# Nine instead of eight of a turn's 64 edge tiles get their source rows by one-hot products in a two-model graph kernel

## What was changed

Tile 55, the last of quad 13, leaves the gathers and becomes the first tile of the first batch of products, which is then 5 tiles (640 edges) wide; the second stays 4 wide. GpSimd issues 55 gathers in a turn. Each of the 49 blocks of the first batch is compared with 640 edges and used by five products, in PSUM banks 2 to 6. The sums of quad 13 wait for three gathers and for the moved tile. The source numbers of a batch are loaded from one flat stretch. Buffers are resized: the second block buffer shares one allocation with `p2_piece`.

```diff
+HOT_TILES = (range(NGQ * TQ - 1, (NGQ + 1) * TQ), range((NGQ + 1) * TQ, QR * TQ))
+HOT_FROM = HOT_TILES[0][0]
+MOVES = sum(len(tiles) for tiles in HOT_TILES)
+HOT_EDGES = MOVES * P
+HOT_WIDE = len(HOT_TILES[0]) * P
+def hot_edges(h):
+    return slice((HOT_TILES[h][0] - HOT_FROM) * P, (HOT_TILES[h][-1] + 1 - HOT_FROM) * P)
+def move_before(h, j):
+    return j if h else j - len(HOT_TILES[1]) if j < len(HOT_TILES[1]) else j - MOVES
...
-    k.src_rows = sb("src_rows", [P, HOT, QE], I16)
+    k.src_rows = sb("src_rows", [P, HOT_EDGES], I16)
...
-    k.hot_blocks = (view([BATCH, QE], BF16), k.hot_more)
+    k.hot_blocks = (view([BATCH, HOT_WIDE], BF16), k.hot_more)
...
+    def tiles(self, q):
+        return [t for t in range(q * TQ, (q + 1) * TQ) if not self.hot or t < HOT_FROM]
+    def landed(self, eng, it, q):
+        count = 16 * len(self.tiles(q))
+        eng.wait_ge(self.ring[q], it * count + count)
...
-                for t in range(quads[0] * TQ, (quads[-1] + 1) * TQ):
-                    pool.indirect_dma_start(k.gathered[:, t, :], None, k.gather_tab,
-                                            bass.IndirectOffsetOnAxis(ap=k.src_stage[:, t:t + 1], axis=0))\
-                        .then_inc(ring[t // TQ], 16)
+                for q in quads:
+                    for t in self.tiles(q):
+                        pool.indirect_dma_start(k.gathered[:, t, :], None, k.gather_tab,
+                                                bass.IndirectOffsetOnAxis(ap=k.src_stage[:, t:t + 1], axis=0))\
+                            .then_inc(ring[q], 16)
...
-                for j in range(TQ):
+                for j in range(len(HOT_TILES[h])):
                     if block == 0:
-                        pe.wait_ge(self.rows_moved, nth((it * HOT + h) * TQ + j - TQ))
+                        pe.wait_ge(self.rows_moved, nth(it * MOVES + move_before(h, j)))
                     ins = pe.matmul(k.bank[2 + j][:, 0:NS * D], k.hot_blocks[i % 2][:, b, j * P:(j + 1) * P],
...
-                pe.wait_ge(self.ring[q], it * (16 * TQ) + 16 * TQ)
-            else:
-                pe.wait_ge(self.rows_moved, nth((it * HOT + q - NGQ) * TQ + TQ - 1))
+                self.landed(pe, it, q)
+            if self.hot and (q + 1) * TQ > HOT_FROM:
+                pe.wait_ge(self.rows_moved, nth(it * MOVES + (q + 1) * TQ - 1 - HOT_FROM))
...
-                ins = dve.tensor_scalar(k.hot_blocks[i % 2][:, b, :], k.src_rows[:, h, :], k.node_cols[:, block:block + 1],
-                                        None, ALU.is_equal)
+                ins = dve.tensor_scalar(k.hot_blocks[i % 2][:, b, 0:len(HOT_TILES[h]) * P], k.src_rows[:, hot_edges(h)],
+                                        k.node_cols[:, block:block + 1], None, ALU.is_equal)
...
-            for j in range(TQ):
+            for j, t in enumerate(HOT_TILES[h]):
                 parts = k.bank[2 + j][:, 0:NS * D].rearrange("p (s d) -> p d s", s=NS)
-                dve.tensor_reduce(k.gathered[:, (NGQ + h) * TQ + j, :], parts, AX.X, ALU.add).then_inc(self.rows_moved, 1)
+                dve.tensor_reduce(k.gathered[:, t, :], parts, AX.X, ALU.add).then_inc(self.rows_moved, 1)
```

More of the change, by code:

```diff
@@ L114, in allocate @@
     k.node_cols = sb("node_cols", [P, NB])
-    k.hot_more = sb("hot_more", [P, BATCH, QE], BF16)
-    k.src_rows = sb("src_rows", [P, HOT, QE], I16)
+    k.src_rows = sb("src_rows", [P, HOT_EDGES], I16)
     k.node_of_row = sb("node_of_row", [P, 1])
@@ L129, in allocate @@
     k.biased = k.nfT[:, 0:NB * D].rearrange("p (b d) -> p b d", b=NB)
-    k.p2_piece = sb("p2_piece", [P, 2, TG, NS, D], BF16)
+    pieces = sb("pieces", [P, BATCH * QE + 2 * TG * NS * D], BF16)
+    k.hot_more = pieces[:, 0:BATCH * HOT_WIDE].rearrange("p (b e) -> p b e", b=BATCH)
+    k.late_more = pieces[:, 0:BATCH * QE].rearrange("p (b e) -> p b e", b=BATCH)
+    k.p2_piece = pieces[:, BATCH * QE:].rearrange("p (a t s d) -> p a t s d", a=2, t=TG, s=NS)
     k.gathered = sb("gathered", [P, TR, D])
@@ L137, in allocate @@
     k.rel_clip = sb("rel_clip", [QB, 2, QE], BF16)
-    far = sb("far", [P, 2, QE])
-    k.rel_far = far[0:QB, :, :]
-    k.src_land = far[:, :, :].bitcast(I32)
+    far = sb("far", [P, HOT_EDGES])
+    k.rel_far = far[0:QB, 0:2 * QE].rearrange("p (b e) -> p b e", b=2)
+    k.src_land = far[:, :].bitcast(I32)
     k.base_q = sb("base_q", [QB, 2])
@@ L171, in allocate @@
     FW = DE * EP // P
-    work = sb("work", [P, 9232])
+    work = sb("work", [P, 9664])
     k.edge_raw = work[:, 0:FW]
@@ L198, in allocate @@
     k.pass_onehot = view([2, TQ, W])
-    k.hot_blocks = (view([BATCH, QE], BF16), k.hot_more)
-    k.late_blocks = (k.hot_more[:, :, 0:LATE_EDGES], k.rows[:, :, :].rearrange("p b d -> p (b d)")[:, 0:BATCH * LATE_EDGES // 2]
+    k.hot_blocks = (view([BATCH, HOT_WIDE], BF16), k.hot_more)
+    k.late_blocks = (k.late_more[:, :, 0:LATE_EDGES], k.rows[:, :, :].rearrange("p b d -> p (b d)")[:, 0:BATCH * LATE_EDGES // 2]
                      .bitcast(BF16).rearrange("p (b e) -> p b e", b=BATCH))
@@ L940, in sources @@
         def sources(it):
-            sp.dma_start(k.src_land[:, 0, 0:LATE_EDGES], k.src_by_quad[ds(it * QR + QR - 1, 1), QE - LATE_EDGES:QE]
+            sp.dma_start(k.src_land[:, 0:LATE_EDGES], k.src_by_quad[ds(it * QR + QR - 1, 1), QE - LATE_EDGES:QE]
                          .broadcast_to([P, LATE_EDGES])).then_inc(self.src_landed, 16)
@@ L1069, in sources @@
         def sources():
-            act.copy(k.src_rows[:, 0, 0:LATE_EDGES], k.src_land[:, 0, 0:LATE_EDGES]).then_inc(self.src_turned, 1)
+            act.copy(k.src_rows[:, 0:LATE_EDGES], k.src_land[:, 0:LATE_EDGES]).then_inc(self.src_turned, 1)
         def stage_next(it, c):
@@ L1181, in build @@
                 block = i * BATCH + b
-                ins = dve.tensor_scalar(k.late_blocks[i % 2][:, b, :], k.src_rows[:, 0, 0:LATE_EDGES],
+                ins = dve.tensor_scalar(k.late_blocks[i % 2][:, b, :], k.src_rows[:, 0:LATE_EDGES],
                                         k.node_cols[:, block:block + 1], None, ALU.is_equal)
@@ L1259, in gpsimd, with sources @@
                 pool.sem_inc(self.turns, 1)
-                for t in range(quads[0] * TQ, (quads[-1] + 1) * TQ):
-                    pool.indirect_dma_start(k.gathered[:, t, :], None, k.gather_tab,
-                                            bass.IndirectOffsetOnAxis(ap=k.src_stage[:, t:t + 1], axis=0))\
-                        .then_inc(ring[t // TQ], 16)
-        for q in self.quads:
-            pool.wait_ge(ring[q], NIT * 16 * TQ)
+                for q in quads:
[3 more added lines that the diff above has]
+                            .then_inc(ring[q], 16)
+        for q in self.quads:
+            pool.wait_ge(ring[q], NIT * 16 * len(self.tiles(q)))
+    def sources(self, sp, turn, h):
+        places = hot_edges(h)
+        wide = places.stop - places.start
+        return sp.dma_start(self.k.src_land[:, places], self.k.src_by_quad.rearrange("q e -> (q e)")
+                            [ds(turn * (QR * QE) + HOT_FROM * P + places.start, wide)].unsqueeze(0).broadcast_to([P, wide]))\
+                 .then_inc(self.src_landed[h], 16)
     def sync_first(self, sp):
-        k = self.k
         for h in range(HOT):
-            sp.dma_start(k.src_land[:, h, :], k.src_by_quad[NGQ + h:NGQ + h + 1, :].broadcast_to([P, QE]))\
-              .then_inc(self.src_landed[h], 16)
+            self.sources(sp, 0, h)
     def sync(self, sp):
-        k = self.k
         with sp.Fori(0, NIT) as it:
@@ L1277, in sync @@
                 sp.wait_ge(self.src_turned, it * HOT + h + 1)
-                sp.dma_start(k.src_land[:, h, :], k.src_by_quad[ds(it * QR + QR + NGQ + h, 1), :].broadcast_to([P, QE]))\
-                  .then_inc(self.src_landed[h], 16)
+                self.sources(sp, it + 1, h)
     def scalar(self, act):
@@ L1285, in sources @@
         def sources(h):
-            return act.copy(k.src_rows[:, h, :], k.src_land[:, h, :])
+            return act.copy(k.src_rows[:, hot_edges(h)], k.src_land[:, hot_edges(h)])
         if self.hot:
@@ L1306, in steps @@
                 for q in self.of_chunk(c):
-                    act.wait_ge(self.ring[q], it * (16 * TQ) + 16 * TQ)
+                    self.landed(act, it, q)
                 act.copy(k.src_stage[:, c * CT:(c + 1) * CT], k.src_cols[:, ds((it + 1) * TR + c * CT, CT)])\
```

## The program it belongs to

```python
def gcn_conv(x, row, col, ew, W, b):
    h = x @ W
    deg = segment_sum(ew, col) + 1.0
    dinv = where(deg > 0, rsqrt(deg), 0.0)
    norm = dinv[row] * ew * dinv[col]
    agg = segment_sum(h[row] * norm[:, None], col)
    return agg + h * (dinv * dinv)[:, None] + b
h = relu(gcn_conv(x, row, col, edge_weight, W1, b1))
h = relu(gcn_conv(h, row, col, edge_weight, W2, b2))
```

## Where the time went without the edit

| | |
|---|---|
| median of 3 runs | 3072.35 us (3069.94 to 3072.67) |
| the profiled execution | 3074.55 us, span 3072.8 us |
| mean granted TensorE clock | 0.886 |
| PE, DVE, ACT, POOL busy | 87%, 67%, 21%, 71% |
| gathers of the two passes (L1261) | 1456, mean 969 ns |
| one-hot products (L1355) | 2 x 5096, 759.3 and 658.4 us busy |
| one-hot blocks (L1396), 128x512 | 2 x 1274, mean 385 and 380 ns |

### Its profile

One profiled execution on the slowest core, in us unless ns is written; L12 is line 12 of the kernel. 1 busy time (PEld: TensorE's weight loads), 2 busy tenths in 40 slices (PEclk: granted clock), 3 DMA queues, 4 the chain that ended last, 5 costly groups with the idle time before them and its releaser, 6 DMA issues. The chain is left out here.

```text
span 3072.8 us, 67195 instructions
## 1 busy us (share of the span) xinstructions
PE 2673.6 (87%) x20859; PEld 2136.7 (70%) x20859; DVE 2045.2 (67%) x6645; ACT 657.6 (21%) x1353; POOL 2190.8 (71%) x2297
## 2 busy tenths in 40 slices
PE   5645599999999979889999899998989999999988
PEld 4511288888888867767777677777777777777777
DVE  5766577777777766666666666666666666666666
ACT  3356444444444442200000000003000000000000
POOL 3777667777777717777777777774777777777774
PEclk6555599999999979999999999997999999889998
DMA  6333333434434312211111211112111111111112
GB/s 166 108 119 110 119 109 112 113 102 116 110 103 124 104 51 52 49 46 47 46 46 46 50 47 46 46 42 70 49 45 47 45 45 46 47 45 45 45 45 55
DMA packets 167659, 219.75 MB, mean 72 GB/s; under 512 B 101034, under 2 KB 109454, under 8 KB 167406
## 3 DMA queue, kind: packets, MB, share of 16 engines
q0 software_dynamic: 73840, 120.91, 16.3%
q1 hardware_dynamic: 93582, 97.36, 10.3%
q10 hardware_dynamic: 112, 0.22, 0.0%
HBM read 192.10 MB, written 26.22 MB: 71 GB/s over the span
## 5 line engine op out<-in xcount | busy, mean ns | idle before, releaser
L1261 POOL DMA_INDIRECT gathered<-gather_tab,src_stage x1456 | 1410.7, 969 | 541.4 <-issue 539.9
L1355 PE MATMUL bank<-work 128*128 128x288 bf16 x5096 | 759.3, 314 | 86.4 <-DVE work L1396 86.4
L1355 PEld LDWEIGHTS bank<-work 128*128 128x128 bf16 x5096 | 541.4, 109 | 265.3 <-DVE work L1396 50.8
L931 POOL DMA_INDIRECT gathered<-gather_tab,src_stage x585 | 563.9, 964 | 186.0 <-issue 174.5
L1355 PE MATMUL bank<-work,hot_more 128*128 128x288 bf16 x5096 | 658.4, 287 | 9.7 <-DVE hot_more L1396 8.7
L1355 PEld LDWEIGHTS bank<-work,hot_more 128*128 128x128 bf16 x5096 | 496.1, 100 | 130.7 <-DVE hot_more L1396 9.4
L1396 DVE TENSOR_SCALAR hot_more<-src_rows,node_cols 128x512 bf16<-128x512 int16 x1274 | 402.9, 385 | 36.3 <-issue 27.0
L1437 DVE TENSOR_TENSOR aggT<-aggT,bank 96x42 f32 x416 | 81.0, 195 | 494.4 <-PE bank L1370 444.8
L1370 PEld LDWEIGHTS bank<-work,gathered 128*96 128x96 f32 x3328 | 322.2, 165 | 119.9 <-issue 60.8
L1370 PE MATMUL bank<-work,gathered 128*96 128x42 f32 x3328 | 334.9, 253 | 80.0 <-DMA gathered<-gather_tab,src_stage 60.7
L1396 DVE TENSOR_SCALAR work<-src_rows,node_cols 128x512 bf16<-128x512 int16 x1274 | 397.4, 380 | 0.4
(11 more groups left out here) (184 smaller groups left out, 2713.5 us busy)
## 6 DMA issues: line engine op xcount, KB each, us to landing
gathered<-gather_tab,src_stage POOLq DMA_INDIRECT x2249, 2.4
work<-rel_tab SPq DMA_DIRECT2D x52, 512.0 KB
work<-edge_tab SPq DMA_DIRECT2D x104, 144.0 KB
far<-in_src_by_quad SPq DMA_DIRECT2D x56, 256.0 KB, 3.3
stash_tab<-gathered POOLq DMA_DIRECT2D x13, 768.0 KB, 3.8
gathered<-stash_tab SPq DMA_DIRECT2D x13, 768.0 KB
gather_tab<-rows SPq DMA_DIRECT2D x36, 192.0 KB
work<-p_tab SPq DMA_DIRECT2D x208, 23.6 KB
```

Of the source, the lines that this page charges most:

```text
L931: pool.indirect_dma_start(k.gathered[:, t, :], None, k.gather_tab, bass.IndirectOffsetOnAxis(ap=k.src_stage[:, t:t + 1], axis=0))\
L1261: pool.indirect_dma_start(k.gathered[:, t, :], None, k.gather_tab, bass.IndirectOffsetOnAxis(ap=k.src_stage[:, t:t + 1], axis=0))\
L1355: ins = pe.matmul(k.bank[2 + j][:, 0:NS * D], k.hot_blocks[i % 2][:, b, j * P:(j + 1) * P], k.parts[:, block, :, :].rearrange("p s d -> p ...
```

## On the chip

The kernel now needs 1.6% more time.

The changed kernel took 3123.2 us (median of 4 runs, 3118.09 to 3124.11) against 3071.7 us before (4 runs too): a ratio of 1.0165, interval 1.0147 to 1.0183. It is slower by 51 us. The profiled execution took 3124.11 us, with a span of 3122.4 us and a mean granted clock of 0.912 instead of 0.886.

The account below looks back on a forecast made before the run. GpSimd's gathers bound the 72 us turn; after the change TensorE would: 69.0 us without slack plus 6.3 and 0.3 is 75.6 us, growth taken as 3.0 instead of 3.6, over 26 turns 78 us: 3150 us, 8 in 10 between 3100 and 3185.

Parts of the forecast that it names:

- GpSimd sets the turn before, and TensorE is close behind: Second pass: GpSimd's issue of gathers bounds a turn; TensorE waits for gathers only 2.6 us a turn.
- A turn of 72 us for all 26: Turn before the change: 56 gathers at about 1.28 us, read from slices at 2508 and 2580 us.
- 49 products of 288 columns cost 6.3 us: TensorE, each turn: 28 matmuls took 3.60 us at full clock, so the 49 added take 6.3 us.
- The wider builds put 0.3 us into the stop: VectorE at the turn's start: first build a quarter wider, about 0.1 us on each of seven operations, 0.3 us counted.
- A slack of 3.0 us a turn in all: TensorE, each turn: 2.6 us of waits for gathers plus some slack hidden in busy time, 3.0 us together.
- slices at a granted clock of 0.62 that stay: Around a turn's two stops for VectorE's blocks: the low-clock slices come from the order of steps and stay.
- one thin slice: TensorE, second pass: the slice at 2571 us does 65 matmuls, against 84 at 2517 us at the same full clock.
- The 0.6 us a turn that I expected back: TensorE with fewer pauses overlaps its weight loads better: 3.0 us a turn taken instead of 3.6.
- a growth of 3.0 us a turn, 78 us in all: All 26 turns: TensorE's turn outgrows the old one by 3.0 us, 78 us together, giving 3150 us.
- the 70.7 us of the forecast: GpSimd's turn after the change: 55 gathers at 1.28 us, put at 70.7 us.
- The rival, that TensorE absorbs the products whole and 33 us are won: Pauses and low-clock slices absorb the added matmuls; GpSimd still sets the turn, 3039 us; faster by over 0.2%: 0.08.

## Afterwards

### Why the prediction was right in its direction and too high in its size

**The main cause.** The kernel became 51 us slower (3123.2 against 3071.7 us) because the change makes TensorE the bound. With 8 tiles and gathers that never held it up, TensorE's turn took 67.1 us in the first pass and 65.9 us in the second, 66.5 us in the mean (seven gathers of a turn left out, 2979 us in all); its waits for VectorE's blocks are part of that. The 49 added products take 7 x 0.86 = 6.0 us, since a step of 35 takes 4.46 us and one of 28 takes 3.60 us. That would be 72.5 us; the changed kernel's turns take 71.9 and 71.7 us, while its 55 gathers need 70.5 and 69.9 us. Before, GpSimd's 56 gathers held the turns at 70.2 and 70.8 us in the mean. Leaving 48 of the 49 products out, with everything else of the change kept, brought the time to 3067 us, that of before; leaving six gathers out of the changed kernel brought nothing (3122 against 3123 us, turns of 71.6 and 71.7 us), so there the gathers neither set the pace nor slow the products down.

**GpSimd sets the turn before, and TensorE is close behind: right, but not for every turn.** Late turns of the second pass were 71.7 us apart, as 56 gathers at 1.28 us make. The first turns of a pass were not paced so: in the first pass the first two, counted from middle stop to middle stop (a stop is TensorE's wait for a block of VectorE at a turn's start and in its middle), took 67.9 and 67.4 us, with no wait for a gather, because GpSimd's first gather came 16.7 us before TensorE's first product (1155.16 and 1171.86 us). And in about half of the first pass's turns a gather came every 1.25 us, 56 in 69.9 to 70.1 us. A turn of 72 us for all 26 was too much; the mean of twelve was 70.5 us. Where nothing waits for a gather the added products are paid in full: the stretch from a pass's first product to its first middle stop grew from 37.4 to 43.7 us in the first pass and from 37.6 to 43.8 us in the second. The next turn of the first pass grew from 67.9 to 74.0 us, but 2.7 us of that are a block at the low clock (7.15 instead of 4.46 us), and the one after it from 67.4 to 71.6 us.

**49 products of 288 columns cost 6.3 us: right.** They took 6.0 us. A product costs 0.86 us / 7 = 0.123 us. By the Trainium skill, TensorE: Matmul & The Clock Gate, section "Wait — 56ns, not 53.3ns?", matmuls at the full clock start N / 2.4 GHz plus about 2.5 ns apart; for 288 columns that makes an estimate of 122.5 ns, and the trace agrees.

**The wider builds put 0.3 us into the stop: right in its order.** TensorE's wait for the first block of a turn grew from 1.0 us to 1.2 or 1.3 us where the blocks were 640 and not 512 wide. Building them 512 wide, with the ninth tile's products kept, shortened a turn by 0.4 to 0.5 us.

**A slack of 3.0 us a turn in all, and slices at a granted clock of 0.62 that stay: the step that failed.** TensorE's own turn with 8 tiles was forecast as 69.0 us and measured as 66.5 us. Against the 71.7 us of a turn that gathers paced, the slack is 5.2 us and not 3.0; against the mean turn it is 4.0 us, and over the whole kernel the run without those gathers won 79 us (by the ratio 0.9744) to 90 us (by the medians, 2979.2 against 3069.0 us), 3.0 to 3.5 us for each of 26 turns. I read the slack from visible waits and from one thin slice. What I took as fixed, the clock, was in part a result of the waits: from 2200 to 2900 us it was granted at 0.92 of 2.4 GHz before, at 0.96 without the waits for gathers and at 0.97 in the changed kernel. The first block of 28 after each stop took 6.20 and 6.46 us in late turns before, mostly at 1.2 GHz; in the changed kernel many first blocks, of 28 or 35, took the full clock's 3.60 or 4.46 us, and the others 5.27 us, with a few of 7.2 us. The waits for gathers aren't the only thing that lowers it: without them such blocks of 28 still took 5.3 or 6.4 us in many turns. The 0.6 us a turn that I expected back did not come from better overlapped weight loads, as 28 products at full clock took 3.60 us before and after.

**The sum.** The forecast was a growth of 3.0 us a turn, 78 us in all; measured were 51 us, and the turns between middle stops grew by 1.7 and 0.9 us. (55 gathers at 1.28 us are 70.4 us, not the 70.7 us of the forecast; nothing hangs on it.) In the profiles, the twelve turns between middle stops give 20.1 us in the first and 10.8 us in the second pass, the two first stretches 12.5 us, and the passes start 6.9 us later; what is left, between and behind the passes, is -0.7 us. The later start lies ahead of the first product, and its cause is open: with the width put back to 4 and the new buffers kept, the kernel took 3070.9 us (ratio 1.0022, 0.9998 to 1.0046) and its first product started at 1175.5 us. That start was at 1171.9 to 1175.5 us in three kernels with 8 tiles of products and at 1178.7 to 1182.1 us in three with 9, a single profile each.

**The rival, that TensorE absorbs the products whole and 33 us are won: wrong, but half of it is true.** With 24 of the 49 products left out the kernel took 3066 us, so about half of them are absorbed. Nor would 33 us have come in: with 55 gathers and only one of the added products it took 3067 us, where 3039 us was the rival's sum. Five of its turns are TensorE's again, at 68.3 us, and one gather off GpSimd's turn can save there nothing. In the rest of the first pass the gathers came more slowly than before (over that pass 1.286 us each, before 1.266 us), for a reason that stays open.

### What to carry to other kernels

Before work is moved from the engine that sets the pace to the one behind it, measure the second engine's own turn: leave enough of the first one's work out and time the kernel. Here that number (66.5 us against a turn of 70.5 us) would have said at once that some 4 of the 6 us a turn are free and the other 2 are paid; half a tile's products fitted and a whole tile's did not. The visible waits for gathers were less than that slack here (2.6 us a turn), as TensorE also ran at a higher clock without them; and the turns at the start of a pass had no such waits at all.

### What the runs showed of the hardware

The low clock came with waits that were short. Before, no wait of a late turn was over 2.0 us: ahead of its middle stop there were four of 0.4 to 0.8 us for gathers, then the stop of 1.9 us. After it the next block ran mostly at 1.2 GHz (timeline of TensorE in the kernel before; last column: the idle time before, and what ended it):

```profile
2565.32 3.60 PE L1355 MATMUL bank<-work,hot_more 128*128 128x288 bf16 x28
2569.57 0.85 PE L1370 MATMUL bank<-work,gathered 128*96 128x42 f32 x8 [0.65 <-DMA gathered<-gather_tab,src_stage]
2570.25 3.60 PE L1355 MATMUL bank<-work 128*128 128x288 bf16 x28
2574.65 0.84 PE L1370 MATMUL bank<-work,gathered 128*96 128x42 f32 x8 [0.80 <-DMA gathered<-gather_tab,src_stage]
2575.32 3.60 PE L1355 MATMUL bank<-work,hot_more 128*128 128x288 bf16 x28
2579.64 1.53 PE L1370 MATMUL bank<-work,gathered 128*96 128x42 f32 x16 [0.71 <-DMA gathered<-gather_tab,src_stage]
2583.07 6.20 PE L1355 MATMUL bank<-work 128*128 128x288 bf16 x28 [1.91 <-DVE work L1396]
```

The same stop of 1.8 us in the changed kernel, with nothing idle ahead of it, left the clock at 2.4 GHz at 2562 us and took it down for a part of the block at 2488 us:

```profile
2559.55 1.48 PE L1403 MATMUL bank<-work,gathered 128*96 128x42 f32 x16
2562.82 3.60 PE L1388 MATMUL bank<-work 128*128 128x288 bf16 x28 [1.79 <-DVE work L1429]
```

```profile
2488.59 5.27 PE L1388 MATMUL bank<-work 128*128 128x288 bf16 x28 [1.80 <-DVE work L1429]
```

The Trainium skill, TensorE: Matmul & The Clock Gate, section "HAM oscillation — how this bites in real kernels", tells of a kernel whose waits for data, 3 to 5 us each, lower the clock again and again. The trace agrees that such waits go with a lower clock, 0.92 with the waits for gathers and 0.96 without, but here none was over 2.0 us.

A fall of the clock can also cost less than its block says. In the changed kernel's first pass the turn that starts at 1251.85 us has its first block at 7.15 us and takes 72.37 us; the next one has it at 4.49 us, 2.66 us less, and takes 71.59 us, only 0.78 us less. In that one TensorE then stood 1.60 us for VectorE's second block of products, in the slow one not at all:

```profile
1251.85 7.15 PE L1388 MATMUL bank<-work 128*128 128x288 bf16 x35 [1.22 <-DVE work L1429]
1258.84 0.80 PE L1403 MATMUL bank<-work,gathered 128*96 128x42 f32 x8
1259.46 4.46 PE L1388 MATMUL bank<-work,pieces 128*128 128x288 bf16 x35
```

```profile
1324.22 4.49 PE L1388 MATMUL bank<-work 128*128 128x288 bf16 x35 [1.22 <-DVE work L1429]
1328.55 0.80 PE L1403 MATMUL bank<-work,gathered 128*96 128x42 f32 x8
1330.94 4.46 PE L1388 MATMUL bank<-work,pieces 128*128 128x288 bf16 x35 [1.60 <-DVE pieces L1429]
```

In the second pass that wait isn't there (at 2446.59 us the first block took 4.48 us and the second followed without one). Why VectorE's second block comes late in the first pass alone is open.

A comparison of 640 columns on VectorE took 392 and 399 ns, one of 512 columns 373 and 383 ns: a quarter more columns for 4 to 5% more time. The Trainium skill, VectorE: DVE Perf Modes, section "The TRN2 errata — SBUF-src ops pay a fixed extra latency per instruction", describes a fixed cost in each instruction; these rows agree that most of the time here is fixed: 128 columns more cost 16 and 19 ns, so by an estimate 512 columns account for 64 to 76 ns of the 373 and 383 ns.
